# Moving the query loads to the time their buffer is free, and the key loads to fixed steps

## The diff under test

The first half of the padded queries of block t + 2 is loaded in block t, once chunk 32 of block t + 1 has been computed (at head 12 of block t); before, it was requested at the start of block t + 1. For block 1 it is requested ahead of the loop. In a SyncE block, the maxima rows of the second half now come first. GpSimd's key loads, until now in four groups of three, each behind a wait for maxima rows, are issued one by one at six fixed steps in each of blocks 1 and 2.

```diff
+KEYS_AT = (2, 6, 15, 18, 21, 24)
...
         def sp_block(sp, blk, last=False):
             t, b, i = blk
+            sp_max_rows(sp, blk, 1)
             if last:
-                sp_max_rows(sp, blk, 1)
                 return
             ahead = following(blk)
-            sp.wait_ge(s1_done, t * CHUNKS + 32)
-            if ahead[0] == BPB:
-                sp.wait_ge(q_stored[1], 48)
-            sp_load_qz(sp, ahead, 0)
-            sp_max_rows(sp, blk, 1)
             sp.wait_ge(s1_done, t * CHUNKS + 64)
             sp_load_qz(sp, ahead, 1)
             sp.wait_ge(s2_done, t * STEPS + 16)
             sp_load_qd(sp, ahead, 0)
+            if t + 2 < BLOCKS:
+                sp.wait_ge(s1_done, (t + 1) * CHUNKS + 32)
+                if t + 2 == BPB:
+                    sp.wait_ge(q_stored[1], 48)
+                sp_load_qz(sp, following(ahead), 0)
             sp_max_rows(sp, ahead, 0)
             sp.wait_ge(s2_done, t * STEPS + 32)
             sp_load_qd(sp, ahead, 1)
...
             sp_max_rows(sp, (0, 0, 0), 0)
+            sp.wait_ge(s1_done, 32)
+            sp_load_qz(sp, (1, 0, 1), 0)
             sp.wait_ge(hT_done[1], 2)
             sp.dma_start(h_dram[:, SEQ:2 * SEQ], hT[1]).then_inc(h_stored[1], 16)
...
-            for half in range(4):
-
-                t, hf = 1 + (half + 1) // 2, 1 - half % 2
-                pool.wait_ge(c_loaded[hf], (t + 1) * 64)
-                for slot in range(3 * (half % 2), 3 * (half % 2) + 3):
-                    if half < 2:
-                        load_keys(slot)
+            for t in (1, 2):
+                for n, step in enumerate(KEYS_AT):
+                    pool.wait_ge(s2_done, t * STEPS + step)
+                    if t == 1:
+                        load_keys(n)
                     else:
-                        load_minus_keys(slot)
+                        load_minus_keys(n)
             ffn_pool(pool)
```

## The program it belongs to

```python
pre = silu(x @ Wpre + bpre)
logits = einsum('bnc,bmc->bnm', pre, pre) / sqrt(c)
q, k, v = (heads(x @ W) for W in (Wq, Wk, Wv))       # b h n d, h = 16, d = 8
score = einsum('bhnd,bhmd->bhnm', q, k) / sqrt(dh)
attn = softmax(pi[0] * logits[:, None, :, :] + score, axis=-1)
out = einsum('bhnm,bhmd->bhnd', attn, v)
out = out.transpose(0, 2, 1, 3).reshape(b, n, h * dh) @ Wproj + bproj
return out + residual
```

## The kernel as it stood

| what | value |
|---|---|
| time, median of 3 runs | 640.34 us (638.73 to 649.8) |
| profiled execution, its time / its span | 639.77 us / 638.0 us |
| TensorE busy with matmuls | 572.4 us (90%) |
| VectorE busy | 448.0 us (70%) |
| ScalarE busy | 360.2 us (56%) |
| chain that ended last: PE / DVE / DMA | 68% / 11% / 8% |
| of it, DMA `qz<-q_parts` | 5% |
| TensorE L403 waiting for DMA `qz<-q_parts` | 5.9 us in 2 waits |

### Profiler output for the unedited kernel

The page is one execution under the profiler, slowest core; times in us unless marked ns, Lnnn a source line. Parts: engine busy times, 40 slices in busy tenths (PEclk is TensorE's granted clock), DMA queues, the critical chain, the costliest instruction groups (busy, mean ns, idle before and its releaser), DMA issues.

```text
span 638.0 us, 13144 instructions
## 1 busy us (share of the span) xinstructions
PE 572.4 (90%) x5199; PEld 306.5 (48%) x5199; DVE 448.0 (70%) x1338; ACT 360.2 (56%) x442; POOL 106.2 (17%) x119
## 2 busy tenths in 40 slices
PE   5799989999999997999999999999998659888970
PEld 4343645555454453545545545555544355337830
DVE  6688686898788786878978978999803686322323
ACT  3566767667766764676776676666694213123420
POOL 6610088701000040000000000000000000710045
PEclk9999999999999999999999999999998957899995
DMA  4411013004242444101101020010057000113323
GB/s 103 103 53 41 7 64 124 26 14 64 26 78 42 55 84 135 37 2 40 37 2 41 2 38 28 12 40 19 10 188 207 1 0 2 49 50 94 104 63 103
DMA packets 45124, 34.90 MB, mean 55 GB/s; under 512 B 4712, under 2 KB 41832, under 8 KB 44968
## 3 DMA queue, kind: packets, MB, share of 16 engines
q1 hardware_dynamic: 37368, 22.10, 13.4%
q0 software_dynamic: 2768, 9.61, 6.7%
q10 hardware_dynamic: 4928, 2.36, 1.3%
HBM read 22.92 MB, written 10.49 MB: 52 GB/s over the span
## 4 chain that ended last, share of the span: by engine, by line
PE 68%; DVE 11%; DMA 8%; issue 4%; ACT 3%; SPq 2%; POOL 2%; POOLq 0%; ACTq 0%; DVEq 0%
PE psum L599 13%; PE psum L494 13%; PE psum L403 9%; PE psum L413 8%; DMA qz<-q_parts 5%; PE psum L370 5%; DVE junk L423 3%; PE psum L922 2%; PE psum L1418 2%; POOL kd L836 2%; ACT work L664 2%; PE psum L857 2%; PE psum L849 2%; PE psum L380 2%; PE psum L508 2%
## 5 line engine op out<-in xcount | busy, mean ns | idle before, releaser
L423 DVE CUSTOM_DVE_ANT_0 junk<-psum,logits 128x512 bf16<-128x512 f32 x512 | 341.0, 691 | 73.7 <-PE psum L403 38.5
L664 ACT ACTIVATE work<-psum 128x1024 f32<-128x1024 f32 x256 | 251.5, 1021 | 103.6 <-PE psum L599 102.9
L599 PE MATMUL psum<-qd,kd 128*128 128x256 bf16 x1024 | 156.0, 273 | 0.6 <-DMA qd<-cT 0.2
L494 PE MATMUL psum<-work,v_aug 128*9 128x256 f32 x2048 | 152.9, 381 | 0.0
L599 PEld LDWEIGHTS psum<-qd,kd 128*128 128x128 bf16 x1024 | 98.6, 98 | 51.0 <-issue 14.0
L403 PE MATMUL psum<-kd,qz 128*128 128x512 bf16 x286 | 109.0, 383 | 11.0 <-DMA qz<-q_parts 5.9
L413 PE MATMUL psum<-kd,qz 128*32 128x512 bf16 x904 | 89.5, 386 | 5.3 <-DVE row_max L423 5.3
L494 PEld LDWEIGHTS psum<-work,v_aug 128*9 128x9 f32 x2048 | 51.6, 91 | 43.8 <-issue 5.0
L403 PEld LDWEIGHTS psum<-kd,qz 128*128 128x128 bf16 x286 | 27.8, 97 | 63.6 <-DVE row_max L423 40.6
L413 PEld LDWEIGHTS psum<-kd,qz 128*32 128x32 bf16 x904 | 23.6, 95 | 46.6 <-DVE row_max L423 19.2
L816 POOL MEMSET work<- 128x128 f32 x1 | 0.2, 209 | 255.3 <-PE psum L494 255.3
(11 more groups left out here) (202 smaller groups left out, 517.3 us busy)
## 6 DMA issues: line engine op xcount, KB each, us to landing
qd<-q_parts SPq DMA_DIRECT2D x24, 96.0 KB
sorted_tokens<-zero_rows POOLq DMA_DIRECT2D x8, 256.0 KB, 10.0
kd<-L_ffn_gate_up_proj SPq DMA_DIRECT2D x1, 2048.0 KB, 11.5
kd<-sorted_tokens SPq DMA_DIRECT2D x8, 256.0 KB, 2.7
expert_outputs<-kd ACTq DMA_DIRECT2D x8, 256.0 KB, 2.3
qd<-q_parts SPq DMA_DIRECT2D x24, 64.0 KB
k_parts<-kd POOLq DMA_DIRECT2D x6, 256.0 KB, 2.8
kd<-k_parts POOLq DMA_DIRECT2D x6, 256.0 KB, 8.2
```

The costliest lines, as they stand in the source:

```text
L423: dve.tensor_tensor_reduce(out=junk[:, c % 2, :], in0=psum[:, S1B + c % 2, :], in1=logits[:, t % 2, nt, half * CH:(half + 1) * CH], scale= ...
L494: mm = pe.matmul(avp[32 * j:32 * j + DH + 1, g % 2, :], v_aug[:, vb, m, g * GH + j, :], probs[:, g % 2, j, m, :], start=(m == 0), stop=(m ...
L599: mm = pe.matmul(s2p[:, m, :], kd[:, b, h, keys], qd[:, h, :], start=False, stop=True, skip_group_check=True)
L664: act.activation(probs[:, g % 2, h % GH, 4 * st:4 * st + 4, :], s2p[:, 4 * st:4 * st + 4, :], ACT.Exp).then_inc(exp_done, 1)
```

## Forecast, written ahead of the run

TensorE was taken to bound the kernel from block to block. From 640.3 us, 7.3 us came off for the query waits and what they disturb, 1.5 us went on for a new wait: 634.5 us, range 632 to 639 us.

## Measured

Run time went down by 1.3%.

| | before | after |
|---|---|---|
| time, median of 22 runs | 646.94 us (638.04 to 652.75) | 634.05 us (629.49 to 644.06) |
| its lower group of times: number, range, median | 9, 638.04 to 643.31, 640.34 us | 14, 629.49 to 635.89, 633.77 us |
| its higher group of times | 13, 646.15 to 652.75, 648.49 us | 8, 640.85 to 644.06, 641.69 us |
| profiled execution, its time / its span | 639.77 / 638.0 us | 629.49 / 627.8 us |
| TensorE waits for `qz<-q_parts` | 5.9 us | none |

The ratio is 0.9866, 95% interval 0.9835 to 0.9897: the kernel became 1.3% faster, which is 8.6 us of 640.3 us (6.6 to 10.6 us). In a part of the executions of either kernel, and of the kernels of the experiments, the time is some 8 us longer, and these stand in the medians of the first row in full and in the ratios in part (4 of 5 of them in that of the held-back zero stores, 2 of 6 in that of the swap).

A forecast was written before the change was run, and what follows sets the result against it.

The forecast's parts named there:

- a new wait: Block 3: maxima rows, behind a query load and beside 2 MB of stores, land 1 to 4 us late; 1.5 us charged.
- the main term: Blocks 2 and 3: requesting the first half of the padded queries earlier removes TensorE's waits and what they disturb, 7.3 us.
- 5.9 us of waits: TensorE's two waits for padded-query loads, 4.5 us at most, should surely go: 5.9 us in all.
- both ingredients: The query half is requested only at the block's start, and shares the DMA engines with key loads and, once, zero stores.
- the longer case: The 58.72 us interval, where the zero stores issued at 234.44 us share the DMA engines with the query load.
- The late rows in every block: All seven blocks: first matmul's rows land over 1 us late behind the moved query load, giving back 7 us or more; about 641 us.

## Afterwards

### Why the prediction was right in the main, and where it missed

The prediction was 634.5 us in a range of 632 to 639 us. The median came to 634.05 us, but it is better judged by the change: 5.8 us were forecast (7.3 us of gain, less 1.5 us for a new wait), and the ratio says 8.6 us, between 6.6 and 10.6 us. The times of either kernel fall in two groups, and group against group the medians fell by 6.6 us (640.34 to 633.77 us) and 6.8 us (648.49 to 641.69 us). The direction and the main term were right, and the total was too small. That the median came within 0.5 us of the forecast is luck: that median mixes 14 executions of 629.49 to 635.89 us with 8 of 640.85 us and more, and the forecast started from 640.34 us, the median of three.

**The main cause.** The kernel is faster because TensorE no longer waits for the first half of the padded queries in blocks 2 and 3. The two block intervals (from head 10 of one block to head 10 of the next) fell from 53.98 and 58.72 us to 52.72 us each, 7.26 us in all. The prediction said 7.3 us and read it from the same intervals. It counted 5.9 us of waits as sure and the rest as what they disturb; the trace shows the rest: after the 4.5 us wait the granted clock was 0.58 from 253 to 257 us.

**Why the waits were there.** They needed two things at once, and removing either is enough. The query half was requested at the block's start, behind a half of `qd` (the queries of the second score matmul) in SyncE's queue and 1.3 us after GpSimd had begun to issue three key loads; and GpSimd's transfers, in block 3 the zero stores too, shared the DMA engines in just that time. With the SyncE lines of the change alone (ratio 0.983 to the kernel before), the intervals were 52.72 us under the old traffic. With the GpSimd lines alone (ratio 0.980, from three executions), they were 52.72 and 52.71 us with the old request. Even a swap of the two SyncE loads at the block's start, with nothing else moved, gave 52.72 us twice (ratio 0.993). The swap put the request ahead of the `qd` half and also 1.3 us ahead of the key loads, and no run tells which of the two did it. So the nine heads of lead and the fixed steps of the key loads are not both needed. The prediction named both ingredients but treated the change as one cure, and did not see that it holds two.

**Which traffic.** With the 2 MB of zero stores alone held back, the long interval fell from 58.72 to 53.07 us (ratio 0.994): with the request at its old place the stores, not the keys, made most of the loss. The prediction named them only as "the longer case", which fits.

The swap fits what the Trainium skill's page "DMA: Bandwidth & Descriptors" says in "Queues, rings and completion order": each DMA engine consumes one ring's descriptors in order, and goes round between the queue rows that have work. By that rule a load behind another in SyncE's queue pays GpSimd's turns for both. The traces agree as far as they go: behind the `qd` half the load of block 3 came in at 252.84 us, 19.2 us after its request began, and TensorE waited 4.5 us for it at head 5; ahead of it there was no wait at head 5. They would look the same if the place ahead of the key loads had done it.

**The step that missed.** The prediction charged 1.5 us for a new wait: block 3's maxima rows, queued behind the moved query load and beside the zero stores, which now start earlier. The stores did start earlier, at 218.75 us instead of 234.44 us, and the rows were requested until 230.49 us. But the transfers beside them cost nothing visible. Each store landed 5.2 us after its issue in the median, where it was 10.0 us before, so by an estimate from these numbers more than half of them were in when the first of the rows was requested at 227.80 us. SyncE's last request of those rows after the change:

```profile
229.86 0.63 SPq L470 DMA_DIRECT2D qd<-cT  x1
```

TensorE's first matmul that reads them ran at 232.25 us, and the interval was 52.72 us. The term measured 0 us instead of 1.5 us. The late rows in every block, named as the strongest way to the other side, did not come either: the four intervals from head 10 of block 1 to head 10 of block 5 (the marks go on at 316.72 and 369.44 us) are all 52.71 or 52.72 us.

**What stays open.** With 7.3 us in place of 5.8 us the forecast ratio is 0.9886, inside the interval of 0.9835 to 0.9897. The profiled executions differ by 2.9 us more. That lies in the feed-forward part, where the granted clock was 0.86 and 0.79 in two stretches before and 1.00 in the same stretches after. Executions of one kernel differ by that much too: the profiled one after, 629.49 us, is the shortest of its kernel, 4.3 us below the median of its group. Beside the 6.6 and 6.8 us, the 7.26 us of the two intervals leave no further gain to explain. The longer executions were 13 of 22 before and 8 of 22 after, and whether the change makes them rarer was not settled.

### What to carry to other kernels

Where a compute engine waits for a load, look first at what is requested just ahead of it, in its own DMA queue and in the others, and put the load with the nearest deadline first: here one swap of two loads removed both waits, with 2 MB of stores still right behind. Then ask which bulk transfers without a deadline share the DMA engines in that time, and move these. Count a long wait of TensorE with the time at half clock behind it: the waits of 1.4 and 4.5 us cost 7.26 us, as the clock fell behind the longer one. And where the times of one kernel spread wider than the gain, compare marks in the trace around the place that was changed: here they gave 7.26 us, and the timed ratio 6.6 to 10.6 us.

### What the runs showed of the hardware

A small VectorE cast can stand still until a GpSimd memset ends. GpSimd fills rows of `kd` in block 0 with two memsets of 6.9 and 6.5 us. VectorE casts a 128x16 tile (`c_parts`) near that time, in 0.20 us as a rule. With the GpSimd part of the change alone, the profiled execution showed:

```profile
118.29 6.49 POOL L1369 MEMSET kd<- 32x7680 f32 x1
119.52 5.33 DVE L439 CAST c_parts<-neg_max 128x16 bf16<-128x16 f32 x1
```

The cast took 5.33 us and ended at 124.85 us, as the memset ended (124.78 us). TensorE then waited 5.4 us for the row maxima behind it, and the mean granted clock from 126 to 130 us was 0.56. In the profile of the swap of the two loads the cast took 5.39 us in the same way. From head 10 of block 0 to head 10 of block 1 the kernel with the GpSimd part then took 167.29 - 107.67 = 59.62 us in its chain of waits. The kernel after took 158.57 - 105.66 = 52.91 us, so the collision cost 6.7 us there. In the profile after the change the cast began 0.40 us ahead of the second memset's start instead of 1.23 us behind it:

```profile
110.93 6.92 POOL L1369 MEMSET kd<- 32x8192 f32 x1 [2.16 <-issue]
117.51 0.40 DVE L439 CAST c_parts<-neg_max 128x16 bf16<-128x16 f32 x1
117.91 6.50 POOL L1371 MEMSET kd<- 32x7680 f32 x1
117.95 0.23 DVE L441 TENSOR_TENSOR c_parts<-neg_max,c_parts 128x16 bf16<-128x16 f32 x1
```

It ended after 0.40 us, as the first memset ended (110.93 + 6.92 = 117.85 us), and the `TENSOR_TENSOR` behind it took its 0.23 us beside the second one.

The Trainium skill's page "SBUF — State Buffer" says in "Who interferes with whom" that a VectorE cast in a two-port mode and a GpSimd instruction take one port pair as an exclusive lock, and that the later one blocks until the other is done. The trace agrees: 5.33 us of cast up to the memset's end. This collision may be what makes a part of the executions some 8 us longer: of the six profiled executions, the two that show it took 640.82 and 641.28 us and lie in the higher group of their kernels' times, and the four without it lie in the lower group. No kernel with the memsets moved was run, so this is not shown.
